# ScalarE normalises the second tiles of the wide heads, and the first wide layer opens in another order

**Profiler page.** The page is one execution under the profiler, slowest core; times in us unless marked ns, Lnnn a source line. Parts: engine busy times, 40 slices in busy tenths (PEclk is TensorE's granted clock), DMA queues, the critical chain, the costliest instruction groups (busy, mean ns, idle before and its releaser), DMA issues.

```text
span 305.1 us, 6715 instructions; the slowest of 8 cores (304.0 to 305.1 us)
## 1 busy us (share of the span) xinstructions
PE 286.2 (94%) x2356; PEld 256.2 (84%) x2356; DVE 209.3 (69%) x569; ACT 201.8 (66%) x541; POOL 154.7 (51%) x204
## 2 busy tenths in 40 slices
PE   7789999898799999999999999999999999998996
PEld 7567777687699999999888999999997887766585
DVE  0389999578877878877578778778756013688340
ACT  8489999557675666766386856766757335587652
POOL 8183990546869777788617678776392000000000
PEclk9999999999999999999999999999999999999999
DMA  5599556251678579786953687531034300000000
GB/s 147 126 290 321 200 206 197 84 166 43 208 218 265 209 200 311 228 208 210 280 201 52 227 218 272 179 99 34 3 139 118 159 0 0 2 0 2 2 0 18
DMA packets 10514, 44.55 MB, mean 146 GB/s; under 512 B 1137, under 2 KB 2161, under 8 KB 9202
## 3 DMA queue, kind: packets, MB, share of 16 engines
q1 hardware_dynamic: 7890, 29.98, 31.6%
q0 software_dynamic: 2448, 13.63, 14.7%
q10 hardware_dynamic: 144, 0.52, 0.6%
HBM read 44.00 MB, written 0.13 MB: 145 GB/s over the span
## 4 chain that ended last, share of the span: by engine, by line
PE 56%; POOL 15%; issue 9%; DVE 9%; ACT 7%; DMA 2%; SPq 0%; DVEq 0%; POOLq 0%; ACTq 0%
PE banks L1591 8%; PE banks L1707 5%; POOL wide_qkv L1364 5%; PE banks L1688 4%; PE banks L1650 4%; PE banks L1663 4%; POOL wide_qkv_last L1364 4%; PE banks L1260 4%; ACT gqa_Sm L977 4%; PE banks L1268 3%; PE banks L868 3%; DMA first_a<-in_first_a 2%; POOL wide_wo L1347 2%; PE banks L1674 2%; PE banks L560 2%
## 5 line engine op out<-in xcount | busy, mean ns | idle before, releaser
L1797 ACT ACTIVATE banks<-banks,wide_nmax 128x257 f32<-128x257 f32 x64 | 28.4, 444 | 41.1 <-DVE wide_nmax L1888 41.1
L1364 POOL TENSOR_TENSOR wide_qkv<-wide_qkv_full,wide_qkv 128x768 fp32r<-128x768 f32 x22 | 40.0, 1839 | 0.2
L1535 POOL TENSOR_TENSOR shared<-wide_v_full,shared 128x512 fp32r<-128x512 f32 x16 | 20.6, 1287 | 28.4 <-ACT shared L1790 28.4
L977 ACT ACTIVATE gqa_Sm<-gqa_Sm,gqa_nmax 128x256 f32<-128x256 f32 x64 | 31.9, 502 | 1.5 <-DVE gqa_nmax L1091 1.3
L1663 PE MATMUL banks<-shared 128*128 128x258 f32 x192 | 29.6, 286 | 2.7 <-DVE wide_Pr L1898 1.8
L1688 PE MATMUL banks<-shared 128*128 128x256 f32 x192 | 30.2, 293 | 0.0
L1898 DVE TENSOR_SCALAR wide_Pr<-banks,wide_rec 128x256 f32<-128x256 f32 x64 | 28.0, 480 | 1.1
L1663 PEld LDWEIGHTS banks<-shared 128*128 128x128 f32 x192 | 25.4, 189 | 4.0 <-DVE wide_Pr L1898 1.8
L1707 PE MATMUL banks<-wide_wo,wide_ctxT 128*128 128x256 f32 x192 | 25.9, 282 | 0.8 <-DVE wide_ctxT L1909 0.8
L1888 DVE TENSOR_REDUCE wide_nmax<-banks 128x1 f32<-128x257 f32 x64 | 24.5, 419 | 2.9 <-PE banks L1663 2.8
L1707 PEld LDWEIGHTS banks<-wide_wo,wide_ctxT 128*128 128x128 f32 x192 | 23.8, 188 | 1.9 <-DVE wide_ctxT L1909 1.2
(11 more groups left out here) (249 smaller groups left out, 756.5 us busy)
## 6 DMA issues: line engine op xcount, KB each, us to landing
wide_qkv_full<-in_qkv SPq DMA_DIRECT2D x16, 768.0 KB, 5.3
wide_qkv<-in_qkv POOLq DMA_DIRECT2D x11, 768.0 KB, 6.2
wide_wo_full<-in_wo SPq DMA_DIRECT2D x16, 256.0 KB, 4.2
wide_qkv_last<-in_qkv POOLq DMA_DIRECT2D x5, 768.0 KB, 5.1
value_rows<-in_bv SPq DMA_DIRECT2D x2, 1024.0 KB, 13.3
learned_value_rows<-in_bias_v SPq DMA_DIRECT2D x2, 1024.0 KB, 15.7
mlp_w<-in_w_fc SPq DMA_DIRECT2D x2, 1024.0 KB, 8.2
mlp_w<-in_mlp_w SPq DMA_DIRECT2D x2, 1024.0 KB, 7.9
```

Of the source, the lines that this page charges most:

```text
L977: nc.scalar.activation(Sm[:, m % SM, at], Sm[:, m % SM, at], ACT.Exp, bias=nmax[:, m % SM, x:x + 1], scale=-1.0, accum_out=sums[:, m // (2 ...
L1364: pool.tensor_tensor(self.qkv[g % self.QKV_RING][:, 1, piece], self.qkv_full[:, g % 2, piece], self.qkv[g % self.QKV_RING][:, 0, piece].bi ...
L1797: nc.scalar.activation(psS[:, n % RING, 0:self.KS], psS[:, n % RING, 0:self.KS], ACT.Exp, bias=self.nmax[:, n % 4:n % 4 + 1], accum_out=se ...
```

**Old kernel.**

| What | Before |
| --- | --- |
| median of 3 runs | 306.84 us (306.69 to 307.69) |
| the profiled execution's own time | 306.91 us |
| its span on the slowest core | 305.1 us |
| TensorE busy | 286.2 us (94%) |
| VectorE busy | 209.3 us (69%) |
| ScalarE busy | 201.8 us (66%) |
| GpSimd busy | 154.7 us (51%) |
| normalising, line 1898, VectorE | 64 tiles, 28.0 us, 480 ns each |
| exponentials, line 1797, ScalarE | 64 tiles, 28.4 us, 444 ns each |
| granted TensorE clock, all cores | 0.999 to 1.0 |

**Task.**

```python
def _cross_attention(q_in, kv_in, wq, bq, wk, bk, wv, bv, wo, bo, bias_k, bias_v):
    b, q_len, _ = q_in.shape
    t = kv_in.shape[1]
    qh = (q_in @ wq + bq).reshape(b, q_len, H, K)
    kh = (kv_in @ wk + bk).reshape(b, t, H, K)
    vh = (kv_in @ wv + bv).reshape(b, t, H, K)
    kh = jnp.concatenate([kh, jnp.broadcast_to(bias_k, (b, 1, H, K))], axis=1)
    vh = jnp.concatenate([vh, jnp.broadcast_to(bias_v, (b, 1, H, K))], axis=1)
    scale = jnp.sqrt(jnp.asarray(K, q_in.dtype))
    logits = jnp.einsum('bqhk,bthk->bhqt', qh, kh) / scale
    weights = jax.nn.softmax(logits, axis=-1)
    ctx = jnp.einsum('bhqt,bthk->bqhk', weights, vh).reshape(b, q_len, H * K)
    return ctx @ wo + bo
...
h = _layer_norm(x, ln1_scale, ln1_offset)
x = res + _cross_attention(h, xf_1, wq1, bq1, wk1, bk1, wv1, bv1, wo1, bo1, bias_k1, bias_v1)
```

**Change tried.** The second score tile of every wide head is normalised by ScalarE, with a semaphore of its own (`normed_by_act`); VectorE keeps the first tile and the reciprocals. In the first wide layer alone, the third head's queries are projected ahead of the first score, into `psQ` in place of `psO`; the projections of heads 4 and 5 (the fifth and the sixth) are put between the two score tiles of steps 2 and 3; and ScalarE and VectorE follow that order. The list of semaphore names, which gains one, is left out here.

```diff
         i = h % self.H
         if kind == "k":
             return self.psT[:, 0:S] if i == 2 else self.psQ[:, i * S:(i + 1) * S]
+        if h == 2:
+            return self.psQ[:, 0:S]
         return (self.psO, self.psS[:, (2 * h) % self.RING], self.psO)[i][:, 0:S]
 
     def first_values(self, layer):
...
                 project(h, 0, self.place("q", h), h_parts, LOW_LAST[2:]).then_inc(s.qk_done, 1)
 
         def third_queries(h):
-            pe.wait_ge(s.qk_lo, self.lowered("q", h - 2))
+            pe.wait_ge(s.qk_lo, self.lowered("k", 1) if h == 2 else self.lowered("q", h - 2))
             project(h, 0, self.place("q", h), h_parts, LOW_LAST).then_inc(s.qk_done, 1)
 
         def fill(n, h0):
...
 
         def queries_and_keys(h):
             weights_ready(h)
-            pe.wait_ge(s.qk_lo, self.lowered("q", h - 2) if h % H == 3 else self.lowered("qk", h - 1))
+            pe.wait_ge(s.qk_lo, self.lowered("q", h - 2) if h == H + 3 else self.lowered("qk", h - 1))
             project(h, 1, psQ[:, S:2 * S], c_parts, LOW_LAST)
             project(h, 0, psQ[:, 0:S], h_parts, LOW_LAST).then_inc(s.qk_done, 1)
 
...
             for qt in qts:
                 n = 2 * h + qt
                 if n >= RING:
-                    pe.wait_ge(s.normed, n - RING + 1)
+                    last = n - RING
+                    pe.wait_ge(s.normed_by_act if last % 2 else s.normed, last // 2 + 1)
                 for x, y in TERMS:
                     ins = nc.tensor.matmul(psS[:, n % RING, 0:self.KW], qk[:, h % QK, x, qt * P:(qt + 1) * P],
                                            qk[:, h % QK, y, S:S + self.KW], start=(x, y) == (0, 0),
...
                 ins.then_inc(s.scored, 1)
 
         def turn(h):
-            pe.wait_ge(s.normed, 2 * (h + 1))
+            pe.wait_ge(s.normed, h + 1)
+            pe.wait_ge(s.normed_by_act, h + 1)
             if h >= 1:
                 pe.wait_ge(s.pt_lo, h)
             for qt in range(2):
...
             first_queries(h0)
             if layer == 1:
                 self.single.keys(pe, psQ, 1)
+            else:
+                third_queries(2)
             for i in range(H + 2):
                 if i == 1:
                     score(h0 + 1, (0,))
...
                     pe.wait_ge(s.qk_lo, self.lowered("q", h0 + 2))
                     self.single.join_keys(pe, psO, 0)
                     score(h0 + 2, (1,))
+                elif layer == 0 and i in (2, 3):
+                    score(i, (0,))
+                    queries_and_keys(i + 2)
+                    score(i, (1,))
                 elif i < H:
                     score(h0 + i)
-                if i == 0:
+                if layer == 1 and i == 0:
                     third_queries(h0 + 2)
-                if 4 <= i + 2 < H:
+                if 4 + 2 * (layer == 0) <= i + 2 < H:
                     queries_and_keys(h0 + i + 2)
                 if layer == 1 and i == 3:
                     self.single.join_keys(pe, psO, 1)
...
                                      bias=self.nmax[:, n % 4:n % 4 + 1], accum_out=self.sums[:, h % 2, qt:qt + 1]
                                      ).then_inc(s.exped, 1)
 
+        def second_norm(h):
+            act.wait_ge(s.rec_ready, h + 1)
+            if h >= 2:
+                act.wait_ge(s.turned, h - 1)
+            nc.scalar.activation(self.Pr[:, h % 2, 1, :], psS[:, (2 * h + 1) % RING, 0:S], ACT.Copy,
+                                 scale=self.rec[:, h % 2, 1:2]).then_inc(s.normed_by_act, 1)
+
         def high_turned(h):
             act.wait_ge(s.turned, h + 1)
             if h >= 2:
...
             if layer == 1:
                 high_v(first)
                 self.single.copy_keys(act, psQ)
+            else:
+                high("q", 2)
             for i in range(H + 2):
                 if i == 0:
                     exponentials(h0)
                     if layer == 0:
                         high_v(first)
+                    second_norm(h0)
                     exponentials(h0 + 1, (0,))
-                    high("q", h0 + 2)
+                    if layer == 1:
+                        high("q", h0 + 2)
                     high_qk(h0 + 3)
                     exponentials(h0 + 1, (1,))
+                elif layer == 0 and i in (2, 3):
+                    exponentials(i, (0,))
+                    high_qk(i + 2)
+                    exponentials(i, (1,))
                 elif 2 <= i < H:
                     exponentials(h0 + i)
                 if i == (2, 4)[layer]:
                     high_v(second)
-                if 4 <= i + 2 < H:
+                if 4 + 2 * (layer == 0) <= i + 2 < H:
                     high_qk(h0 + i + 2)
+                if i == 0:
+                    second_norm(h0 + 1)
+                elif 2 <= i < H:
+                    second_norm(h0 + i)
                 if 1 <= i <= H:
                     high_turned(h0 + i - 1)
                 for h in self.keys_at(layer, i):
...
             dve.wait_ge(s.rec_ready, h + 1)
             if h >= 2:
                 dve.wait_ge(s.turned, h - 1)
-            for qt in range(2):
-                nc.vector.tensor_scalar(self.Pr[:, h % 2, qt, :], psS[:, (2 * h + qt) % RING, 0:S],
-                                        self.rec[:, h % 2, qt:qt + 1], None, ALU.mult).then_inc(s.normed, 1)
+            nc.vector.tensor_scalar(self.Pr[:, h % 2, 0, :], psS[:, 2 * h % RING, 0:S], self.rec[:, h % 2, 0:1], None,
+                                    ALU.mult).then_inc(s.normed, 1)
 
         def low_turned(h):
             dve.wait_ge(s.pt_hi, h + 1)
...
                 take_v(first)
             low("q", h0)
             low("q", h0 + 1)
+            if layer == 0:
+                low("q", 2)
             for i in range(H + 2):
                 for g in self.values_at(layer, i - 1):
                     take_v(g)
...
                     take_v((first, second)[layer])
                     top(h0 + 1, (0,))
                     norm(h0)
-                    low("q", h0 + 2)
+                    if layer == 1:
+                        low("q", h0 + 2)
                     top(h0 + 1, (1,))
                     low_qk(h0 + 3)
+                    norm(h0 + 1)
                     if layer == 0:
                         take_v(second)
-                    norm(h0 + 1)
+                elif layer == 0 and i in (2, 3):
+                    top(i)
+                    low_qk(i + 2)
+                    norm(i)
                 elif 2 <= i < H:
                     top(h0 + i)
                     norm(h0 + i)
-                if 4 <= i + 2 < H:
+                if 4 + 2 * (layer == 0) <= i + 2 < H:
                     low_qk(h0 + i + 2)
                 if 1 <= i <= H:
                     low_turned(h0 + i - 1)
```

More of the change, by code:

```diff
@@ L1372 @@
              "exped", "rec_ready", "normed", "turned", "pt_hi", "pt_lo", "pv_done", "ctx_ready", "o_done",
-             "pool_step"]
+             "pool_step", "normed_by_act"]
     def __init__(self, k):
@@ L1377, in __init__ @@
          self.scored, self.maxed, self.exped, self.rec_ready, self.normed, self.turned, self.pt_hi, self.pt_lo,
-         self.pv_done, self.ctx_ready, self.o_done, self.pool_step) = [k.sem(f"wide_{n}") for n in self.NAMES]
+         self.pv_done, self.ctx_ready, self.o_done, self.pool_step, self.normed_by_act) = [k.sem(f"wide_{n}") for n in self.NAMES]
 class WideHeads:
```

**After the run.** The edit hardly moved the run time (+0.19%).

The changed kernel takes 307.54 us (median of 17 runs, 307.0 to 308.15), the kernel before 306.84 us in the same runs: a ratio of 1.0019, with a 95% interval of 1.0011 to 1.0027. It is slower by 0.6 us by that ratio (0.7 us between the medians), which is within 0.3%. The slowest core's span went from 305.1 us (core 2) to 305.9 us (core 1).

The account below looks back on a forecast made before the run. The prediction took TensorE to bound the wide layers. It summed 306.84 us before, 0.8 us for the first layer's opening and 0.4 us at that layer's end to 308.0 us, range 306.2 to 308.9.

Parts of the forecast that it names:

- TensorE bounds the wide layers, and VectorE's relief buys nothing in the steady part: Wide layers' steady part: TensorE busy 51.54 of 52 us, so saving VectorE 480 ns a head gains nothing.
- The third head's queries fill TensorE's 0.84 us wait ahead of the first score: First layer's opening: six matmuls, half of the 1.44 us that twelve take, fill TensorE's 0.84 us idle time.
- The 1.55 us wait ahead of the third head's second tile only moves, and the opening costs 0.8 us: First layer's opening: fifth head's projection 0.9 us earlier, second head's context product and all behind about 0.5 us later; +0.8 us.
- The first maximum: First layer's opening: VectorE lowers the third queries ahead of the first maximum, which comes about 0.45 us later.
- ScalarE's second cast of values: First layer's opening: the values' cast that GpSimd's next weights follow moves from 80.49 to about 82.2 us.
- GpSimd's weights then hold TensorE for some 0.4 us: First layer's opening: GpSimd's next weights follow the later values' cast and hold TensorE some 0.4 us more.
- At the end of the first layer the pass delays the weights of the next layer's first keys by 0.4 us: First layer's end: ScalarE's extra pass precedes the values' cast that releases GpSimd; the next layer's first keys start about 0.4 us later.
- The second layer loses 0 to 0.2 us in its opening and nothing in its steady part: Second layer: its opening changes by 0 to 0.2 us, its steady part by none.

Follow-up runs that it names:

- ScalarE's pass alone: The kernel before, in its old order, with ScalarE normalising each wide head's second score tile; 308.33 us, ratio 1.0053 to the kernel before.
- the new order alone: The changed kernel with VectorE normalising both score tiles again and the first layer's changed opening kept; 306.54 us, ratio 0.9997 to the kernel before.

**Why the prediction was right in the sum and wrong in two of its terms.**

**Main cause of the outcome.** The change gives ScalarE one more normalising pass a head, and from the third step of a layer on this pass stands ahead of ScalarE's copy of the head's transposed weights, of its cast of the values and of its part of the context (the product of weights and values). That costs time at the ends of the two layers and in the second layer's opening; what the first layer's opening gains does not make up for it. By the profiles of one undisturbed core, the first layer's opening gains 0.31 us and its end loses 0.36 us; the second layer's opening loses 0.25 us and its last steps 0.57 us. At the first layer's end the loss shows as a wait of 0.39 us for GpSimd's weights, ahead of the second layer's first keys, where the profile of the kernel before notes no wait. The two layers together take 0.86 us more, and the last store lands 0.35 us sooner. That the pass and not the new order makes the second layer longer, 82.30 us instead of 81.48 us, is shown by the two parts alone: with ScalarE's pass alone it took 82.26 us, with the new order alone 81.49 us. That the place of the pass matters is shown by a kernel in which it stands behind the copy in the last three steps of the second layer and in two steps at the end of the first: the second layer took 81.59 us and the first 80.25 us instead of 80.62, and the kernel 305.76 us, where the kernel before took 306.58 us beside it. The loss in the second layer's opening stayed.

**How the second layer's last steps lengthen.** In the second layer's last two steps that score a head, TensorE's program holds no projections of later heads, which in the earlier steps give it work meanwhile. That this is why the same pass costs nothing in the steady part is read from the program and not tested by itself. The last head's turn (the transposes of its weights) comes 0.80 us later in the changed kernel, counted from VectorE's addition of the first layer's output to the residual. The copy ahead of it, on which the turn depends by way of VectorE's low part, started 1.48 us later, though one pass is only 0.47 us. The delay adds up: a later copy holds up ScalarE's and VectorE's work on the context, which stands ahead of the next head's maximum in VectorE's order, and with the maximum the exponentials come later. The last head's first maximum started 72.45 us after that addition before (221.82 - 149.37), 73.22 us after the change (221.32 - 148.10), 0.77 us later. The other 0.71 us are the pass and its wait for the reciprocal: from the start of the last read of an exponential's sum to the start of the copy it took 0.09 us before (223.09 to 223.18 us) and 0.80 us after (222.59 to 223.39 us). Not all of the 1.48 us reaches the turn: VectorE, with one pass less to do, starts the low part 0.62 us after the copy starts (223.39 to 224.01 us), where it took 1.14 us before (223.18 to 224.32 us), and the turn follows that start after 0.83 instead of 0.99 us.

**The forecast.** It said slower, 308.0 us, 306.2 to 308.9. The kernel takes 307.54 us, slower by 0.19%, in the range and on the right side. Its largest chance, 0.43, was on slower by over 0.3%; the outcome within 0.3% had 0.37.

- *TensorE bounds the wide layers, and VectorE's relief buys nothing in the steady part:* right. A pair of heads took 9.41 us before and 9.39 us after. The Trainium skill, Perfetto Trace Analysis, section Optimizing Scalar/DVE Operations, says that handing work from the vector engine to the scalar engine may make sense if the first is saturated. This case's trace agrees as far as it goes: VectorE was not saturated, busy 69% of the span, and its relief bought no time in the steady part.
- *The third head's queries fill TensorE's 0.84 us wait ahead of the first score:* right, the first score starts 3.20 us after the projection of the first queries in both kernels, with the third head's queries now ahead of it. *The 1.55 us wait ahead of the third head's second tile only moves, and the opening costs 0.8 us:* wrong, and of the wrong sign. The opening was 1.05 us faster at the fifth head's score, 0.56 us at the seventh head's projection, and 0.31 us from the sixth head's turn on. The step that failed was following ScalarE and VectorE and adding a delay at each meeting. The first maximum was to come 0.45 us later; it came 4.00 us after the first queries instead of 3.87, 0.13 us later. ScalarE's second cast of values, which GpSimd's next weights wait for, was to move by 1.7 us; counted from the first queries it moved from 11.70 to 11.85 us. Neither part of the change alone does it: at the seventh head's projection the new order alone gained 0.17 us, ScalarE's pass alone lost 0.59 us. With ScalarE's pass alone the 1.55 us wait stays; with the new order alone it is gone, but TensorE waits 0.22 us for VectorE ahead of the second head's turn, which it does not with both.
- *GpSimd's weights then hold TensorE for some 0.4 us:* right in its place, smaller, and mostly for another reason. At the seventh head's projection TensorE starts at 85.54 us, the weights end at 85.49 us; but there it is TensorE that arrives earlier, while the cast comes only 0.15 us later. At the ninth head's the weights do end 0.46 us later (28.40 instead of 27.94 us after the first queries), and TensorE again starts right behind them. From the seventh head's projection to the sixth head's turn, which stands behind the ninth head's projection, 0.25 us of the gain goes.
- *At the end of the first layer the pass delays the weights of the next layer's first keys by 0.4 us:* right, with 0.36 us measured: the keys were 0.31 us ahead at the sixth head's turn and start 0.05 us late. With ScalarE's pass alone it is 0.36 us too, and with the pass put behind the copy in two steps there the loss is gone. The first layer thus ends even, 80.58 against 80.62 us.
- *The second layer loses 0 to 0.2 us in its opening and nothing in its steady part:* right for both, nearly, with 0.25 us in the opening. But the forecast had no term for the last steps, and these lost 0.57 us; the sum went by nothing for the whole layer, which lost 0.82 us.

So two errors of opposite sign, 0.8 us for an opening that ended in a gain of 0.31 us, and nothing for a second layer that lost 0.82 us, nearly cancelled, and the last store's landing took off another 0.35 us that no step foresaw. That the sum was close is in good part luck.

**What to carry to other kernels.**

When work is moved to an engine that has idle time, look at what stands behind it in that engine's order, and check the steps at the ends of a loop by themselves: slack read in the steady part is made of other iterations' work, which is missing there. If the moved work isn't needed until the next step, put it behind what others wait for; here that reordering in five steps turned a loss of 0.2% into a gain of 0.3% on the kernel before, nearly half of which lies in the sooner landing of the last store. And an opening that hangs on several engines should be tried rather than added up.

**What was not expected.**

The last store's landing differs between the kernels, with the same size and the same instructions ahead of it. From issue to landing of the final result, first in the kernel before, then in the changed one, core 2 of each (KB, us to landing):

```profile
out<-answer SPq DMA_DIRECT2D x1, 128.0 KB, 2.1
```

```profile
out<-answer SPq DMA_DIRECT2D x1, 128.0 KB, 1.7
```

On all eight cores, in one profiled execution of each kernel, it takes 2.1 to 2.4 us in the kernel before and with the new order alone, and 1.7 to 1.9 us in the three kernels in which ScalarE normalises the second tiles. On core 2 the span behind the second residual sum is 74.25 us before and 73.90 us after, while the matmuls, activations and vector instructions in it keep their places. This 0.35 us is part of why the kernel lost only 0.6 us when its two layers together lost 0.86 us. Why the store lands sooner was not tried.
